# Local attention: keys without zeros, scores through two row halves of TensorE, and norms taken two groups at a time

### Which function is being tuned?

```python
def attn_layer(x, Wqkv, qs, ksc, Wo):
    q, k, v = jnp.split(x @ Wqkv, 3, -1)            # heads of 64
    q = l2norm(q) * qs
    k = l2norm(k) * ksc
    q = q * cos * scale + rotate_half(q) * sin * scale
    k = k * cos * inv + rotate_half(k) * sin * inv
    out = local_attention(q, k, v)                  # own window and the one before
    return out @ Wo                                 # (heads joined)

def local_attention(q, k, v):
    sim = jnp.einsum('bhwie,bhwje->bhwij', bq, bk2) * QK_SCALE
    sim = jnp.where(mask, -jnp.finfo(sim.dtype).max, sim)
    attn = jax.nn.softmax(sim, -1)
    return jnp.einsum('bhwij,bhwje->bhwie', attn, bv2)
```

### What does the change do?

Keys are kept once (`kT`), laid out as the queries are, and each head's product takes only its own 64 rows of `qT` and `kT`; the two heads of a pair go to two PSUM banks, which now belong to one unit (S is no longer double). The mask product is split over the two banks. Logarithm, exponential and cap run once for two groups. The group's product with the norm and its turning come one tick later, rings grow from 4 to 6, and `values` moves behind `turn` on TensorE and ScalarE.

```diff
-    G_LAG, RING, GRING = 3, 2, 4
+    G_LAG, RING, GRING = 4, 2, 6
-        S = [psum(ctx, nc, f"{tag}_S{i}", [P, UH, KN]) for i in range(2)]
+        S = psum(ctx, nc, f"{tag}_S", [P, 2, CH])
...
+            def add_turned(g):
                 here = t1[:, g % GRING, :, :, :]
                 pool.wait_ge(t1_in, g + 1)
                 pool.wait_ge(t2_in, g + 1)
                 nc.gpsimd.tensor_tensor(here, here, t2[:, g % 2, :, :, :], ALU.add).then_inc(sum_in, 1)
+            def cap(m):
+                r = rn[:, 2 * m % GRING:2 * m % GRING + 2, :]
+                pool.wait_ge(rn_in, m + 1)
+                nc.gpsimd.tensor_scalar(r, r, 1e12, None, ALU.min).then_inc(cap_in, 1)
...
+                if 0 <= at - 3 < NG and at % 2:
+                    cap((at - 3) // 2)
+                if 0 <= at - 3 < NG:
+                    finish_group(at - 3)
                 if 0 <= at - 2 < NG:
-                    finish_group(at - 2)
+                    add_turned(at - 2)
...
             def scores(n):
                 quads, count, rows = unit(n)
                 pe.wait_ge(turned, groups_for(n))
-                need(pe, sub_in, n - 1)
+                need(pe, sub_in, n)
...
+                for r in range(2):
+                    nc.tensor.matmul(S[0:rows, r, 0:count * KN].rearrange("p (i k) -> p i k", i=count), t["ident16"][:, 0:rows], m,
+                                     start=True, stop=False)
                 for i in range(count):
-                    for g, (s, f) in enumerate(quads):
-                        mm = nc.tensor.matmul(S[n % 2][g * SUB:(g + 1) * SUB, 2 * i:2 * i + 2, :], qT[:, f + i, s * SUB:(s + 1) * SUB],
-                                              kx[:, f + i, :, s * SUB - window:(s + 1) * SUB], start=False, stop=i == count - 1)
+                    for r in range(2):
+                        of_head = slice(r * HD, (r + 1) * HD)
+                        for g, (s, f) in enumerate(quads):
+                            mm = nc.tensor.matmul(S[g * SUB:(g + 1) * SUB, r, i * KN:(i + 1) * KN], qT[of_head, f + i, s * SUB:(s + 1) * SUB],
+                                                  kT[of_head, f + i, s * SUB - window:(s + 1) * SUB], start=False, stop=i == count - 1)
                 mm.then_inc(s_ps, 1)
...
-                if at in values_at:
-                    values(values_at[at])
                 if at in unit_at:
                     scores(unit_at[at])
                 if at - TURN in unit_at:
                     turn(unit_at[at - TURN])
+                if at in values_at:
+                    values(values_at[at])
...
+            def inverse_norms(m):
+                pair = slice(2 * m % GRING, 2 * m % GRING + 2)
+                act.wait_ge(ssq_in, 2 * m + 2)
+                need(act, final_in, 2 * m - GRING + 2)
+                nc.scalar.activation(rn[:, pair, :], ssq[:, pair, :], ACT.Ln, scale=2.0 ** 30, bias=chip.eps[:, 2:3]).then_inc(ln_in, 1)
...
-                if of_k:
-                    nc.scalar.activation(kx[0:HD, pairs, 0, at:at + P], view[0:HD], ACT.Copy)
-                    ins = nc.scalar.activation(kx[HD:P, pairs, 1, at:at + P], view[HD:P], ACT.Copy)
-                else:
-                    ins = nc.scalar.activation(qT[:, pairs, at:at + P], view, ACT.Copy)
-                ins.then_inc(turned, 1)
+                nc.scalar.activation((kT if of_k else qT)[:, pairs, at:at + P], view, ACT.Copy).then_inc(turned, 1)
...
-                nc.gpsimd.memset(t["kx"][:, :, :, :], 0.0).then_inc(cleared, 1)
```

More of the change, by code:

```diff
@@ L2154, in local_attention @@
         h_high, h_low = t["h_high"], t["h_low"]
-        hb, kx, mask, tabs, seen = t["hb"], t["kx"], t["mask16"], t["tabs"], t["seen"]
+        hb, kT, mask, tabs, seen = t["hb"], t["kT"], t["mask16"], t["tabs"], t["seen"]
         xns, root = t["xn"], t["root"]
@@ L2170, in unit, with by_pair, scores_of @@
             return quads, count, SUB * len(quads)
+        def by_pair(n, of_unit):
+            _, count, rows = unit(n)
+            return of_unit[0:rows, 0:2 * count].rearrange("p (i r) -> p i r", r=2)
+        def scores_of(n):
+            _, count, rows = unit(n)
+            return S[0:rows, :, 0:count * KN].rearrange("p r (i k) -> p i r k", i=count)
         def turned_back(quads, count):
@@ L2197, in _ @@
         def _(pool):
-            def finish_group(g):
+            def add_turned(g):
                 here = t1[:, g % GRING, :, :, :]
@@ L2203, in finish_group @@
                 nc.gpsimd.tensor_tensor(here, here, t2[:, g % 2, :, :, :], ALU.add).then_inc(sum_in, 1)
-                pool.wait_ge(rn_in, g + 1)
-                nc.gpsimd.tensor_scalar(rn[:, g % GRING, :], rn[:, g % GRING, :], 1e12, None, ALU.min).then_inc(cap_in, 1)
+            def cap(m):
+                r = rn[:, 2 * m % GRING:2 * m % GRING + 2, :]
+                pool.wait_ge(rn_in, m + 1)
+                nc.gpsimd.tensor_scalar(r, r, 1e12, None, ALU.min).then_inc(cap_in, 1)
+            def finish_group(g):
+                here = t1[:, g % GRING, :, :, :]
                 pool.wait_ge(sum_in, g + 1)
-                pool.wait_ge(cap_in, g + 1)
+                pool.wait_ge(cap_in, g // 2 + 1)
                 flat = here.rearrange("p h a c -> p h (a c)")
@@ L2288, in scores @@
                 pe.wait_ge(turned, groups_for(n))
-                need(pe, sub_in, n - 1)
-                m = mask[:, masks.index(tuple(s for s, _ in quads)), :].unsqueeze(1).broadcast_to([P, 2 * count, KN])
-                nc.tensor.matmul(S[n % 2][0:rows, 0:2 * count, :], t["ident16"][:, 0:rows], m, start=True, stop=False)
-                for i in range(count):
-                    for g, (s, f) in enumerate(quads):
-                        mm = nc.tensor.matmul(S[n % 2][g * SUB:(g + 1) * SUB, 2 * i:2 * i + 2, :], qT[:, f + i, s * SUB:(s + 1) * SUB],
-                                              kx[:, f + i, :, s * SUB - window:(s + 1) * SUB], start=False, stop=i == count - 1)
+                need(pe, sub_in, n)
+                m = mask[:, masks.index(tuple(s for s, _ in quads)), :].unsqueeze(1).broadcast_to([P, count, KN])
+                for r in range(2):
+                    nc.tensor.matmul(S[0:rows, r, 0:count * KN].rearrange("p (i k) -> p i k", i=count), t["ident16"][:, 0:rows], m,
+                                     start=True, stop=False)
+                for i in range(count):
+                    for r in range(2):
[3 more added lines that the diff above has]
+                                                  kT[of_head, f + i, s * SUB - window:(s + 1) * SUB], start=False, stop=i == count - 1)
                 mm.then_inc(s_ps, 1)
@@ L2386, in square @@
                                      ACT.Square).then_inc(sq_in, 1)
[L2389 to L2394, removed]
+            def inverse_norms(m):
[3 more added lines that the diff above has]
+                nc.scalar.activation(rn[:, pair, :], ssq[:, pair, :], ACT.Ln, scale=2.0 ** 30, bias=chip.eps[:, 2:3]).then_inc(ln_in, 1)
+                act.wait_ge(ln_in, m + 1)
+                nc.scalar.activation(rn[:, pair, :], rn[:, pair, :], ACT.Exp, scale=-0.5, bias=chip.eps[:, 3:4]).then_inc(rn_in, 1)
             def keep_group(g):
@@ L2472, in _ @@
                     exponents(unit_at[at - 1])
-                if 0 <= at - 2 < NG:
-                    inverse_norm(at - 2)
+                if 0 <= at - 3 < NG and at % 2:
+                    inverse_norms((at - 3) // 2)
                 if (at, "root") in norm_at:
@@ L2508, in rotate @@
                 nc.vector.tensor_tensor(t2[:, g % 2, :, :, :], x[:, :, ::-1, :], table(1), ALU.mult).then_inc(t2_in, 1)
-                need(dve, ln_in, g - GRING + 1)
+                need(dve, ln_in, (g - GRING) // 2 + 1)
                 nc.vector.tensor_reduce(ssq[:, g % GRING, :], sq[:, g % 2, :, :, :].rearrange("p h a c -> p h (a c)"), AX.X,
@@ L2515, in subtract_top @@
                 _, count, rows = unit(n)
-                s, m = S[n % 2][0:rows, 0:2 * count, :], top[0:rows, n % 4, 0:2 * count]
+                s, m = scores_of(n), by_pair(n, top[:, n % 4, :])
                 dve.wait_ge(s_ps, n + 1)
@@ L2520, in subtract_top @@
                 need(dve, pt_ps, n - RING + 1)
-                nc.vector.tensor_tensor(sm[0:rows, n % RING, 0:2 * count, :], s, m.unsqueeze(2).broadcast_to([rows, 2 * count, KN]),
-                                        ALU.subtract).then_inc(sub_in, 1)
+                nc.vector.tensor_tensor(sm[0:rows, n % RING, 0:2 * count, :].rearrange("p (i r) k -> p i r k", r=2), s,
+                                        m.unsqueeze(3).broadcast_to([rows, count, 2, KN]), ALU.subtract).then_inc(sub_in, 1)
             def total(n):
@@ L2763, in local_stack @@
         t["w_high"], t["w_low"] = [sbuf(ctx, nc, f"{tag}_{n}", [P, 3 * heads * HD], F32R) for n in ("w_high", "w_low")]
-        t["kx"] = sbuf(ctx, nc, f"{tag}_kx", [P, heads // 2, 2, WIN])
+        t["kT"] = sbuf(ctx, nc, f"{tag}_kT", [P, heads // 2, WIN])
```

### Where does the old version spend its time?

How to read it: one execution, slowest core, us unless ns; L and a number is a source line. 1 busy time by engine, 2 the same in 40 slices (tenths; PEclk the granted TensorE clock), 3 DMA queues, 4 the chain that set the end, 5 groups by cost and what they waited for, 6 DMA issues and landing times. The chain is left out here.

```text
span 4356.9 us, 62611 instructions; the slowest of 8 cores (4326.7 to 4356.9 us)
## 1 busy us (share of the span) xinstructions
PE 3309.2 (76%) x20320; PEld 1922.6 (44%) x20320; DVE 2961.1 (68%) x4608; ACT 2278.2 (52%) x4411; POOL 2292.0 (53%) x2279
## 2 busy tenths in 40 slices
PE   5467778594888655994759888888898988688676
PEld 2122223351222223651436656656565656544454
DVE  5899992456999566445647667576676767466664
ACT  3533433254555313661138767778786868522365
POOL 0489980041999011760438747667574748322643
PEclk8699998696677766996879999999999999877697
DMA  1286570001333000003213222223232223100221
GB/s 45 32 116 114 110 97 24 11 1 29 100 101 87 5 0 22 1 1 107 68 56 103 88 90 91 92 89 98 88 96 85 94 83 98 51 32 1 70 81 41
DMA packets 126790, 282.65 MB, mean 65 GB/s; under 512 B 22119, under 2 KB 39855, under 8 KB 124290
## 3 DMA queue, kind: packets, MB, share of 16 engines
q1 hardware_dynamic: 125506, 275.50, 23.8%
q0 software_dynamic: 960, 3.15, 0.2%
HBM read 216.44 MB, written 62.14 MB: 64 GB/s over the span
## 5 line engine op out<-in xcount | busy, mean ns | idle before, releaser
L2203 POOL TENSOR_TENSOR L_ffn_l_t<-L_ffn_l_t 128x512 f32<-128x512 f32 x364 | 466.7, 1282 | 158.0 <-DVE L_ffn_l_t L2508 157.8
L503 ACT ACTIVATE L_attn_dA<-L_attn_dt,L_attn_A 128x512 f32<-128x512 f32 x384 | 265.4, 692 | 409.0 <-DVE L_attn_h L636 408.1
L482 PE MATMUL L_attn_Y<-L_attn_hC,ident 128*128 128x512 f32 x768 | 477.0, 736 | 1.8 <-DVE L_attn_xc L660 1.8
L2209 POOL TENSOR_TENSOR L_ffn_l_t<-L_ffn_l_t,L_ffn_l_rn 128x512 f32<-128x512 f32 x364 | 383.4, 1053 | 54.9 <-POOL L_ffn_l_rn L2205 2.4
L474 PE MATMUL L_attn_Cb<-L_attn_parts,L_attn_pick 64*128 64x512 f32 x256 | 151.3, 591 | 235.1 <-DVE L_attn_hC L644 192.0
L550 POOL TENSOR_TENSOR L_attn_dBx<-L_attn_dtx,L_attn_BS 128x512 f32<-128x512 f32 x256 | 317.7, 1269 | 10.0 <-DVE L_attn_h L636 7.4
L2518 DVE TENSOR_REDUCE L_ffn_l_top<-L_ffn_l_S 128x8 f32<-128x512 f32 (+4 forms) x172 | 112.0, 651 | 269.4 <-PE L_ffn_l_S L2295 269.4
L2506 DVE TENSOR_TENSOR L_ffn_l_t<-L_ffn_l_A,L_ffn_tabs_in 128x512 f32<-128x512 f32 x364 | 248.4, 682 | 58.6 <-ACT L_ffn_l_sq L2385 55.7
L474 PEld LDWEIGHTS L_attn_Cb<-L_attn_parts,L_attn_pick 64*128 64x128 f32 x256 | 55.3, 216 | 497.7 <-DVE L_attn_hC L644 423.9
L2385 ACT ACTIVATE L_ffn_l_sq<-L_ffn_l_A 128x512 f32<-128x512 f32 x364 | 215.8, 593 | 106.0 <-PE L_ffn_l_A L2257 101.1
L2257 PE MATMUL L_ffn_l_A<-L_ffn_w_high,L_ffn_h_high 128*128 128x512 f32 x364 | 187.7, 516 | 86.9 <-PEq L2784 62.9
(11 more groups left out here) (424 smaller groups left out, 8928.8 us busy)
## 6 DMA issues: line engine op xcount, KB each, us to landing
L_ffn_vb<-L_ffn_v_rows SPq DMA_DIRECT2D x552, 128.0 KB, 2.8
L_attn_BS<-L_attn_BC_rows SPq DMA_DIRECT2D x128, 512.0 KB, 4.8
L_ffn_v_rows<-L_ffn_l_vt SPq DMA_DIRECT2D x84, 512.0 KB, 2.6
L_attn_CS<-L_attn_BC_rows SPq DMA_DIRECT2D x64, 256.0 KB, 5.6
L_ffn_vb<-L_ffn_v_rows SPq DMA_DIRECT2D x48, 192.0 KB, 2.9
L_ffn_l_wqkv<-in_L_ffn_wqkv SPq DMA_DIRECT2D x5, 1536.0 KB, 8.8
L_ffn_v_rows<-L_ffn_l_vt SPq DMA_DIRECT2D x20, 256.0 KB, 2.9
L_ffn_tabs_in<-in_L_ffn_tabs SPq DMA_DIRECT2D x8, 512.0 KB, 5.4
```

The lines of the kernel that those rows point to most:

```text
L482: nc.tensor.matmul(Y[o][:, half(s)], chip.ident[:, :], hC[:, k % HC, :], start=state(s) == 0, stop=state(s) == NS - 1).then_inc(Y_ps, 1)
L503: nc.scalar.activation(dA[k % DA][:, :], dt[:, o, span(s)], ACT.Exp, scale=A[:, o, state(s):state(s) + 1]).then_inc(dA_in, 1)
L2203: nc.gpsimd.tensor_tensor(here, here, t2[:, g % 2, :, :, :], ALU.add).then_inc(sum_in, 1)
L2209: nc.gpsimd.tensor_tensor(flat, flat, rn[:, g % GRING, :].unsqueeze(2).broadcast_to([P, GH, HD]), ALU.mult).then_inc(final_in, 1)
```

### How fast was the old version?

| | |
|---|---|
| time, 3 runs | 4355.45, 4423.39, 4478.79 us (median 4423.39) |
| profiled execution | 4358.73 us; span 4356.9 us on the slowest core (4326.7 to 4356.9 us) |
| PE (TensorE) busy | 3309.2 us, 76% |
| DVE (VectorE) busy | 2961.1 us, 68% |
| ACT (ScalarE) busy | 2278.2 us, 52% |
| POOL (GpSimd) busy | 2292.0 us, 53% |

### Faster or slower?

Slower: a run takes 1.8% more time than it did.

The changed kernel took 4,437.17 us in the median of 4 runs (4,415.43 to 4,553.2), the kernel before 4,389.42 (4,351.42 to 4,478.79); the ratio is 1.0176, with a 95% interval of 1.0105 to 1.0247: slower, by some 1 to 2.5%. The profiled executions took 4,415.43 us against 4,358.73, their spans 4,413.5 and 4,356.9 us.

What follows compares the result with a forecast made beforehand. It took TensorE as the fullest engine of the eight local-attention stages (172.24 of 200 us busy), though not alone on the path. From 4,358.7 us, -80 - 5 + 50 + 15 = -20; with some longer earlier runs noted, 4,345 us (4,265 to 4,440).

Steps and rivals of the forecast that it cites:

- turning a tick later helps the same waits: Local-attention stages: turning a group later also helps TensorE's waits for ScalarE and GpSimd; no size of its own.
- ScalarE's relief turns into time (80 us): Local-attention stages: ScalarE gets 218 us lighter; half of TensorE's 165 us of waits for ScalarE and GpSimd goes, 80 us.
- the split scores cost TensorE 40 to 65 us: Score products on TensorE: each becomes two of half the columns, 64 weight loads taking about 1.3 us for 0.81; 40 to 65 us.
- the single score bank costs nothing: Scores' PSUM bank, now single: VectorE already sits waiting for scores (269.4 us), so the next tick should find it read.
- the setup gains 5 us: Setup: a 6.93 us memset goes, behind which a VectorE cast ran for 5.97 us; about 5 us saved.
- the extra tick costs 15 us: Local-attention layers: the extra tick of lag costs about 2 us in each of eight layers, 15 us.
- The strongest way to slower: TensorE: doubled instructions pay 25 ns (110 us), single bank stalls units (70 us): 4,460 us; slower by over 2% given 0.15.

### Why the prediction of a small gain was wrong

Forecast were 4,345 us (4,265 to 4,440) and no difference over 2%, as -80 for won waits, -5 for the setup, +50 for the split scores and +15 for the extra tick. Measured were 4,437 us in the median and a ratio of 1.0176 (1.0105 to 1.0247): inside the range, but on the other side of the kernel before.

The change has two parts. The keys' part is the single key copy, the split scores and the single score bank; the norms' part is the pairing of logarithm, exponential and cap, the lag of four ticks, GpSimd's new order and the new place of the values. The main cause is the order of the norms' part. The changed kernel puts a group's sum of rotated halves behind the cap and the product with the norm on GpSimd, while its lag of four ticks lets values, scores and turn fall on one tick. This closes a chain through GpSimd, TensorE and ScalarE that takes 7.33 us for two ticks, against 7.03 before, and makes the turn from one sequence to the next 35.8 us for 32.5. With the sum ahead of the cap and nothing else changed, two ticks took 6.21 us and the turn 32.3 us.

The sizes that follow are counted from the start of the changed stages to the end, in the median of the eight cores, as L2_ffn, behind unchanged stages, began up to 32 us apart on the slowest cores of two runs. The whole change made this stretch 67 us longer (2,186.6 us for 2,119.6). The keys' part alone made it 110 us shorter, so the norms' part costs 177 us. Of these, 126 go when only the sum is put ahead of the cap, and 130 when only the units of the 16-head layers, with their values, move to another tick. Where there is a ratio to the kernel before, it gives the same steps within some 20 us.

**That turning a tick later helps the same waits.** The step that failed. The prediction gave the new order no cost beyond 15 us for the extra tick, and counted it as a help. The waits for ScalarE ahead of the scores did go, from 26.5 to 1.6 us in the L2_ffn stage, but the single key copy did that: with the keys' part alone, nothing turned later, they were 1.5 us, and with its key copy split in two again they were 25.8 us. What the lag and the new order brought instead is the turn's wait for GpSimd's weighting, from 12.8 to 113.9 us, as the lag also moved the units onto the values' ticks. With the units one tick later in the 16-head layers the kernel took 4,300.49 us, 0.9837 of before.

**That ScalarE's relief turns into time (80 us).** Right for one half of it. The prediction took 218 us less of ScalarE and 43 of GpSimd and gave back half of TensorE's waits for both, whichever instructions went. The load was right: ScalarE was busy 209 us less. One copy of the keys fewer was worth 0.55 us of a two-tick period (6.26 us with one copy, 6.81 with two) and 69 us. Halving the logarithms, exponentials and caps showed no gain: in the order that does not close the chain the period was 6.21 us, where the kernel without the norms' part had 6.26, but the whole was 51 us longer. That 80 is near 69 is luck, as the 80 were meant for both halves.

**That the split scores cost TensorE 40 to 65 us.** Wrong in sign. The price of 20 ns for each weight load was read from products of the values, at 96 rows and 64 columns; 64 score loads in half the rows took 0.70 us, 11 ns each, where 32 had taken 0.81. With two key copies left in place, the split scores and the dropped zeros took 42 us off (2,119.6 to 2,077.7), some 4 of them in the first setup. This is what the Trainium skill's page "TensorEngine Tiling (Array Packing)", section "Tiling Modes", lists as eight independent tiles of 64 by 32, each row half with a PSUM bank of its own by its section "Restrictions and Gotchas"; the trace agrees with the first, and the kernel obeys the second.

**That the single score bank costs nothing.** Right: of all waits ahead of the mask products that open each unit, 0.4 us in all were for VectorE's subtraction.

**That the setup gains 5 us.** Right in kind. From the first clearing of `h_high` to the first table load of the stack it took 30.0 us before (2235.54 to 2265.56) and 26.6 after (2223.74 to 2250.36): 3.4 us. The slow cast did not run under the clearing that was dropped, but under the next one, of `vb`, which the dropped one had held back:

```profile
2245.90 6.93 POOL L2803 MEMSET L_ffn_vb<- 128x8192 f32 x1
```

The timeline of the changed kernel's setup:

```profile
2223.74 1.81 POOL L2819 MEMSET L_ffn_h_high<- 128x2048 f32 x1 [53.27 <-POOLq L163]
...
2227.23 6.93 POOL L2820 MEMSET L_ffn_vb<- 128x8192 f32 x1
2236.15 0.43 DVE L2835 CAST L_ffn_mask<-x 128x512 bf16<-128x512 f32 x1 [15.37 <-DMA L_ffn_wqkv<-in_L_ffn_wqkv]
...
2250.36 1.28 ACT L2487 ACT_TABLE_LOAD   x1 [1.62 <-PEq L2802]
```

**That the extra tick costs 15 us.** Not measured by itself. The kernel with the sum first has all of the norms' part and is 51 us longer than the one without it; its turn from sequence to sequence takes 32.3 us for 30.3, three times a layer. How much of the 51 us is the tick, and how much the pairing or the place of the values, stays open.

The strongest way to slower that was named, dearer score instructions and a stalling bank, was not the one that came. Its price was off as well: 110 and 70 us on top of 4,359 are some 4,540 us when little waiting is won back, not 4,460.

Three kernels, with the keys' part alone, with the sum first and with the units one tick later, met at 6.21 to 6.26 us a period. The likely limit is TensorE's own list, an estimate from the changed kernel: 7.33 us less its wait of 1.05 us is 6.28. No run shortened that list alone, so this stays argued.

### What carries over to other kernels?

In a kernel whose engines run fixed lists by tick, the busy time that an edit takes off an engine says little; write down, for one period, what releases what across all engines, and see whether the new order closes a chain that returns to its start within the period. Work that others wait for and whose own inputs are there early (here the sum) belongs ahead of work that waits for another engine (here the cap). And take a changed lag for what it is: it also changes which instructions share a tick, so move one thing at a time, as one half of this change was worth 110 us and the other cost 177. Look at the turns between sequences too, and not at the steady period alone: here more was lost there. And when two kernels differ by 1 to 2%, compare the changed stretch itself: here it began up to 32 us apart, behind unchanged stages.

### What did the runs show of the hardware that was not expected?

- Score products in 64 rows and 32 columns, 64 columns wide, had their weights loaded every 11 ns (64 in 0.70 us), against 25 ns for the full-height ones of twice the width (32 in 0.81 us). By the Trainium skill's page "TensorEngine Tiling (Array Packing)", section "Instruction Overhead", every product pays about 60 cycles, an estimated 25 ns at 2.4 GHz, which would make 1.6 us of the 64 if they paid it one after another; they took less than half of that.
- A cast of 512 columns on VectorE took 5.97 us while GpSimd cleared a tensor of 8,192 columns (from 2245.90 us for 6.93 us; the cast from 2247.14 us), and 0.43 us after the change, when the clearing had ended. The Trainium skill's page "SBUF — State Buffer", section "SBUF: two separate sides", tells of a port pair shared by the two engines: of a GpSimd instruction and a VectorE one in a two-port mode, the one that starts first holds it for its whole length, and the other blocks. The two traces agree with it.
- The fastest order had TensorE no busier: 3,269.9 us with the keys' part alone, 3,276.3 us in the changed kernel, over spans of 4,261.7 and 4,413.5 us. The same 25,292 instructions were busy from 3,245.1 to 3,322.8 us in six kernels.
